# Reciprocal and sigmoid as exponentials of logarithms on ScalarE, two load queues and a new step order in an eight-core macaron block

## The chip, the cores and the metric

The kernel runs on the 8 cores of one Trainium2 chip, one batch row of 1024 tokens by 128 features on each core. The metric is the device time of the slowest core, in microseconds (us). Every core runs the same program on its own data and none waits for another.

## What is computed

Float32 throughout. `_ffn` is a gated sum of 8 experts, and `_attn` a token-shift mixing followed by a recurrence over time:

```python
x = x + 0.5 * ffn(layernorm(x)); x = x + attn(layernorm(x)); x = x + 0.5 * ffn(layernorm(x))

# ffn: scores = x @ gate_w + gate_b, the two best kept (comb), the others 0
h = maximum(x @ w1[e] + b1[e], 0); out = sum_e comb[e] * (h @ w2[e] + b2[e])

# attn: x_sh is x shifted by one token
key, value = mix(x, x_sh, tmk), mix(x, x_sh, tmv)
receptance = sigmoid(x * tmr + x_sh * (1.0 - tmr))
k, v, r = key @ Wk.T, value @ Wv.T, receptance @ Wr.T
q = maximum(u + k_t, w); e1 = exp(-w - q); e2 = exp(u + k_t - q)
a = e1 * a + e2 * v_t; b = e1 * b + e2; wkv_t = a / b
out = (wkv * r) @ Wo.T + bo
```

## The kernel before, in words

The 1024 tokens of a core are four **units** of 256 tokens (two tiles of 128). Each unit goes through the first expert layer (`f` = 0), the attention (L) and the second expert layer (`f` = 1). The recurrence carries from unit to unit, so unit 3's attention comes after that of units 0 to 2. Features lie on the partitions in the attention, tokens in the sums.

All engines walk one list, `ORDER`: a text of steps `name.number`, of which every engine runs, in the order of the text, those that are its own. Semaphores join the engines. There is no scheduler, so the text alone decides what stands behind what on an engine. The number is a unit, or for the expert steps a pair of experts: pair 0 to 15 belong to `f` = 0 (four pairs for each unit) and 16 to 31 to `f` = 1. The names that matter here:

- `stat`, `mom` (VectorE), `rstd` (GpSimd), `norm` (VectorE or ScalarE): a layernorm. `yT`, `y2T` (TensorE) turn it, `hi` (ScalarE) and `lo` (VectorE) split it into two parts.
- `up` (TensorE, 6 matmuls, lines 853 to 857), `relu` (ScalarE, 2 instructions, line 534), `down` (TensorE, 4 matmuls that show as 8 records, line 879).
- `sum` (VectorE, 4 instructions, line 702) weighs a pair's result by `comb` and adds it. For the 8 pairs in `SCALED`, `wa` (ScalarE, 4 instructions, line 496), `fold` and `join` (GpSimd) do this in its place.
- `score`, `sc`, `best`, `comb`, `cs`, `cT`, `cC`, `bias`, `xb`: the gate's scores, the two best, and the bias term to which the sums are added.
- `diff`, `mix_k`, `mix_v`, `mix_r`, `kv` (two matmuls), `dec` (four ScalarE activations: `e2`, `e1`), `scanB`, `scanA` (VectorE scans over time for b and a), `rcp0`, `rcp1` (VectorE reciprocals of b, 128 tokens each, line 750), `tanh` (ScalarE, line 543), `r` (matmul), `wkv`, `wkvr` (line 766), `o` (matmul), `x2` (line 772, the residual sum behind the attention).

The sigmoid comes from tanh: sigmoid(z) = 0.5 + 0.5 tanh(z/2). So `wrh` halves the weights Wr, and `rsum` (a matmul by ones) and `rsumC` form the column of their sums, which `wkvr` adds to the matmul's result while it multiplies it by wkv. A first activation on a dummy column brings ScalarE's function table in.

The loads: the SyncE queue issues x of unit 0, the weights w1 in three pieces, w2 in one, x of units 2 and 3 and the attention weights. ScalarE's queue issues `pack` (small vectors, gate weights), x of unit 1 and b2. Before its first real work TensorE runs 20 records of matmuls on the identity.

## Time and profile before

| | us |
|---|---|
| median of 3 runs | 93.26 (93.1 to 95.8) |
| the profiled execution's own time | 93.16 |
| its span, slowest core (core 5) | 91.3 |
| spans of the 8 cores | 88.6 to 91.3 |

On core 5 TensorE's matmuls are busy for 79.6 us (87% of the span), its weight loads 73.7 (81%), VectorE 74.6 (82%), ScalarE 56.5 (62%) and GpSimd 38.4 (42%). Matmuls are pipelined, so their busy time also holds time in which one ran out with none behind it. The granted TensorE clock was 0.955 of full speed on core 5 in the mean and 1.000 on core 4. The time of an execution is its slowest core's span and some 1.9 us around it (93.16 against 91.3).

### The profile page before, as it was taken

The page shows a single profiled execution, that of the slowest core. Times are in us where ns is not written, and L with a number is a line of the kernel's source. Part 1 is how long each engine was busy: PE and PEld are TensorE (multiplying, and loading weights), DVE is VectorE, ACT ScalarE, POOL GpSimd, SP SyncE. Part 2 cuts the span into 40 slices and gives each one's busy share as a digit, 9 for nine tenths or more (in the row PEclk, how much of TensorE's full clock was granted, in tenths as well). Part 3 has the DMA queues.
Part 4 walks back from the last instruction along what each step waited for, and adds up shares of the span by engine and source line. Part 5 has one row for each costly group of instructions (what it writes and reads, how often), then busy time and mean ns, then how long its engine had stood idle before and what let it go on. Part 6 is the DMA issues. An engine that isn't in the chain of part 4 may idle for free.

```text
span 91.3 us, 2024 instructions; the slowest of 8 cores (88.6 to 91.3 us)
## 1 busy us (share of the span) xinstructions
PE 79.6 (87%) x582; PEld 73.7 (81%) x582; DVE 74.6 (82%) x296; ACT 56.5 (62%) x159; POOL 38.4 (42%) x90
## 2 busy tenths in 40 slices
PE   2958999999999999998799896999989976699840
PEld 2947999999999998997568786899869966599640
DVE  0366482999589999999999899999999997965991
ACT  6013693676876699789829789397954491146300
...
DMA packets 3179, 2.62 MB, mean 29 GB/s; under 512 B 304, under 2 KB 2784, under 8 KB 3168
## 3 DMA queue, kind: packets, MB, share of 16 engines
q1 hardware_dynamic: 2688, 2.23, 7.9%
...
q8 instruction: 5, 0.08, 0.4%
...
## 4 chain that ended last, share of the span: by engine, by line
DVE 30%; PE 29%; issue 15%; POOL 13%; ACT 5%; DMA 5%; DVEq 0%; POOLq 0%
DVE OUT L702 13%; PE O L879 9%; DMA pack<-packed 5%; PE Z L853 5%; PE Z L857 4%; PE Z L854 4%; POOL XA L445 3%; POOL fold L431 3%; PE TR L818 2%; POOL rstd_L L410 2%; DVE X L702 2%; DVE comb L666 2%; DVE XB L677 2%; POOL X1B L450 1%; ACT y_hi L519 1%
## 5 line engine op out<-in xcount | busy, mean ns | idle before, releaser
L879 PE MATMUL O<-w_f,H 128*128 128x128 f32 x252 | 34.3, 282 | 2.7 <-ACT S L496 1.5
L879 PEld LDWEIGHTS O<-w_f,H 128*128 128x128 f32 x252 | 31.3, 195 | 4.4 <-issue 4.3
L534 ACT ACTIVATE H<-Z,pack 128x256 f32<-128x256 f32 x64 | 26.4, 477 | 11.7 <-PE Z L857 11.7
L853 PE MATMUL Z<-y_hi,w_hi 128*128 128x256 f32 x64 | 20.8, 325 | 0.3 <-ACT y_hi L519 0.2
L857 PE MATMUL Z<-y_lo,w_hi 128*128 128x256 f32 x64 | 19.4, 303 | 0.0
L854 PE MATMUL Z<-y_hi,w_lo 128*128 128x256 f32 x64 | 18.8, 294 | 0.0
L853 PEld LDWEIGHTS Z<-y_hi,w_hi 128*128 128x128 f32 x64 | 13.1, 204 | 1.1 <-ACT y_hi L519 1.1
L857 PEld LDWEIGHTS Z<-y_lo,w_hi 128*128 128x128 f32 x64 | 13.1, 204 | 0.6 <-DVE y_lo L631 0.5
L854 PEld LDWEIGHTS Z<-y_hi,w_lo 128*128 128x128 f32 x64 | 13.1, 205 | 0.0
L702 DVE SCALAR_TENSOR_TENSOR OUT<-O,comb,OUT 128x128 f32<-128x128 f32 x42 | 12.6, 344 | 0.6
L702 DVE SCALAR_TENSOR_TENSOR X<-O,comb,X 128x128 f32<-128x128 f32 x36 | 10.2, 342 | 0.2
L496 ACT ACTIVATE S<-O,comb 128x128 f32<-128x128 f32 x32 | 9.1, 373 | 1.9 <-DVE comb L666 1.8
L423 POOL CAST comb_split<-comb 128x32 fp32r<-128x32 f32 x8 | 1.8, 226 | 16.6 <-DVE comb L666 16.6
L431 POOL TENSOR_TENSOR fold<-S 128x256 f32<-128x256 f32 x8 | 6.0, 750 | 5.7 <-ACT S L496 5.5
L519 ACT ACTIVATE y_hi<-TR 128x256 fp32r<-128x256 f32 x8 | 3.1, 384 | 7.0 <-PE TR L818 7.0
L750 DVE RECIPROCAL rcp<-B_ 128x128 f32<-128x128 f32 x8 | 7.2, 928 | 0.0
L410 POOL TENSOR_TENSOR rstd<-var_eps,minus_half 128x2 f32<-128x2 f32 x8 | 6.2, 774 | 0.7
L818 PE MATMUL TR<-ident,Y 128*128 128x128 f32 x16 | 3.3, 286 | 3.0 <-DVE Y L623 2.4
L800 PE MATMUL O<-ident 128*128 128x128 f32 x20 | 4.3, 382 | 1.7 <-POOL ident L394 1.6
L598 DVE BATCH_NORM_STATS2 st<-X 128x6 f32<-128x128 f32 x16 | 3.7, 280 | 2.2 <-DMA X<-x 2.2
L800 PEld LDWEIGHTS O<-ident 128*128 128x128 f32 x20 | 3.9, 287 | 1.9 <-POOL ident L394 1.6
L818 PEld LDWEIGHTS TR<-ident,Y 128*128 128x128 f32 x16 | 1.8, 140 | 4.0 <-DVE Y L623 2.8
...
## 6 DMA issues: line engine op xcount, KB each, us to landing
...
```

The lines of the kernel that those rows point to most:

```text
L410: nc.gpsimd.tensor_tensor(rstd[k][:, here(u)], var_eps[k][:, here(u)], minus_half[:], ALU.pow).then_inc(rstd_made[k], 1)
L431: nc.gpsimd.tensor_tensor(fold[:, n % S_RING], S[:, n % S_RING, 0:UNIT], S[:, n % S_RING, UNIT:2 * UNIT], ALU.add).then_inc(fold_made, 1)
L496: last = nc.scalar.activation(S[:, n % S_RING, at:at + P], o_bank(j)[:, at:at + P], ACT.Copy, scale=comb[f][:, u * TILES + c, e:e + 1])
L534: last = nc.scalar.activation(h_slot(j)[:, toks(k)], z_bank(j)[:, toks(k)], ACT.Relu, bias=b1_col[:, e:e + 1])
L702: nc.vector.scalar_tensor_tensor(out=dst[:, t], in0=out_bank(j, c)[:, k * UNIT + c * P:k * UNIT + (c + 1) * P], scalar=comb[f][:, t, e:e + ...
L750: nc.vector.reciprocal(rcp[:, n], B_[:, n]).then_inc(rcp_made, 1)
L800: nc.tensor.matmul(O[0][:, 0:P], ident[:], ident[:], start=True, stop=True)
L818: last = nc.tensor.transpose(TR[:, c * P:(c + 1) * P], Y[k][:, n], ident[:])
L853: nc.tensor.matmul(z, w1_hi[:, e], y_hi[f][:, toks(u)], start=True, stop=False)
L854: nc.tensor.matmul(z, w1_lo[:, e], y_hi[f][:, toks(u)], start=False, stop=False)
L857: last = nc.tensor.matmul(z, w1_hi[:, e], y_lo[f][:, toks(u)], start=False, stop=True)
L879: last = nc.tensor.matmul(out_bank(j, c)[:, at:at + P], h_slot(j)[:, at:at + P], w2_f[:, PAIR * p + k], start=True, stop=True)
```

## The change

The diff below leaves out the step list but for its first line, and moved waits. What it does:

- **Reciprocal.** `rcp0` and `rcp1` on VectorE go. `lnB` (Ln of b) and `rcp` (Exp of minus that) do a unit's 256 tokens in two ScalarE activations.
- **Sigmoid.** `tanh` goes. `sgE`, `sgL`, `sgX` form exp(-ln(1 + exp(-z))) in three ScalarE activations. With it go `wrh`, `rsum`, `rsumC` and the added column: `wkvr` becomes a plain product of two tensors.
- **Table.** One set with both Exp and Ln is loaded by hand, and no dummy activation runs.
- **Loads.** ScalarE's queue issues the first piece of w1, then `pack`, x of units 1 and 2 and b2. SyncE's issues x of unit 0, the rest of w1, w2 in two pieces, x of unit 3 and the attention weights.
- **Order.** The whole step list is new, with the same 8 pairs on ScalarE (`SCALED` now names experts). On TensorE the wait for a free bank now stands ahead of the other waits of a step. `FILL` and `RSTD_ON_ACT` are empty, so what they switch does nothing. At the start, VectorE's `norm0.0` now stands ahead of the six small instructions on `pack` (`vectors`, `gatew`), behind which it stood before.

```diff
--- before.py
+++ after.py
...
+SYNC_LOADS = ('x.0', 'w1.11', 'w1.23', 'w2.01', 'w2.23', 'x.3', 'att')
+ACT_LOADS = ('w1.00', 'pack', 'x.1', 'x.2', 'b2')
+
+
+
+SCALED = (((), (2, 3), (0, 1, 2, 3), (0, 1, 2, 3)), ((0, 1), (0, 1), (0, 1), ()))
...
-zero.1 zero.0 stat0.0 mom0.0 rstd0.0 vectors.0 gatew.0 norm0.0 w1hi.0 yT0.0 w1lo.0 hi0.0 lo0.0 up.0 w1hi.1 score0.0
...
+zero.0 zero.1 stat0.0 mom0.0 rstd0.0 w1hi.0 norm0.0 vectors.0 yT0.0 gatew.0 w1lo.0 hi0.0 lo0.0 w1hi.1 up.0 w1lo.1
...
+        def load(queue, what):
+
+            name, _, which = what.partition(".")
+            if name == "x":
+                u = int(which)
+                queue.dma_start(X0[:, here(u)], x_t[:, here(u)]).then_inc(x_in[u], 16)
+            elif name in ("w1", "w2"):
+                a, b = int(which[0]), int(which[1])
+                part = slice(a * PAIR, (b + 1) * PAIR)
+                to, of, landed = {"w1": (w1_f, w1, w1_in), "w2": (w2_f, w2, w2_in)}[name]
+                queue.dma_start(to[:, part], of[:, part]).then_inc(landed[a], 16)
+            elif name == "pack":
+                queue.dma_start(pack[:], packed).then_inc(pack_in, 16)
+            elif name == "att":
+                queue.dma_start(att_T[:], att_w).then_inc(att_in, 16)
+            elif name == "b2":
+                queue.wait_ge(b2_zeroed, 1)
+                queue.dma_start(b2_f[0:SPLITS * TILES * E], b2).then_inc(b2_in, 16)
+
+        def piece(name, p):
+
+            parts = [w.partition(".")[2] for w in SYNC_LOADS + ACT_LOADS if w.startswith(name + ".")]
+            return [int(w[0]) for w in parts if int(w[0]) <= p <= int(w[1])][0]
...
         @block.sync
         def _(sp):
-            load(sp, 0)
-            for lo, hi in ((0, 1), (1, 2), (2, 4)):
-                part = slice(lo * PAIR, hi * PAIR)
-                started = sp.dma_start(w1_f[:, part], w1[:, part])
-                started.then_inc(w1_in[lo], 16)
-            sp.dma_start(w2_f[:], w2).then_inc(w2_in, 16)
-            load(sp, 2)
-            load(sp, 3)
-            sp.dma_start(att_T[:], att_w).then_inc(att_in, 16)
+            for what in SYNC_LOADS:
+                load(sp, what)
...
         @block.scalar
         def _(act):
-            act.wait_ge(zeroed, 1)
-            nc.scalar.activation(table_out[:], table_in[:], ACT.Exp)
-            act.dma_start(pack[:], packed).then_inc(pack_in, 16)
-            load(act, 1)
-            act.wait_ge(b2_zeroed, 1)
-            act.dma_start(b2_f[0:SPLITS * TILES * E], b2).then_inc(b2_in, 16)
+            load(act, ACT_LOADS[0])
+            nc.scalar.preload_act_table_set("natural_log_exp_and_others")
+            for what in ACT_LOADS[1:]:
+                load(act, what)
...
-            def receptance(u):
+            def sigmoid_exp(u):
+
                 act.wait_ge(mix_made["r"], nth("mix_r", u))
-                nc.scalar.activation(rec[:, toks(u)], mixed_in["r"][:, toks(u)], ACT.Tanh, scale=0.5).then_inc(rec_made, 1)
+                nc.scalar.activation(rec_log[:, toks(u)], mixed_in["r"][:, toks(u)], ACT.Exp, scale=-1.0).then_inc(rec_exp_made, 1)
+
+            def sigmoid_log(u):
+                if u == 0:
+                    act.wait_ge(columns_set, 2)
+                act.wait_ge(rec_exp_made, nth("sgE", u))
+                nc.scalar.activation(rec_log[:, toks(u)], rec_log[:, toks(u)], ACT.Ln, bias=one_col[:, 0:1]).then_inc(rec_log_made, 1)
+
+            def sigmoid(u):
+                act.wait_ge(rec_log_made, nth("sgL", u))
+                nc.scalar.activation(rec[:, toks(u)], rec_log[:, toks(u)], ACT.Exp, scale=-1.0).then_inc(rec_made, 1)
+
+            def denominator_log(u):
+
+                act.wait_ge(b_made, nth("scanB", u))
+                nc.scalar.activation(log_b[:, toks(u)], B_[:, toks(u)], ACT.Ln).then_inc(log_b_made, 1)
+
+            def reciprocal(u):
+                act.wait_ge(log_b_made, nth("lnB", u))
+                nc.scalar.activation(rcp[:, toks(u)], log_b[:, toks(u)], ACT.Exp, scale=-1.0).then_inc(rcp_made, 1)
...
-            def reciprocal(k):
-                def step(u):
-                    dve.wait_ge(b_made, nth("scanB", u))
-                    n = slice(u * UNIT + k * P, u * UNIT + (k + 1) * P)
-                    nc.vector.reciprocal(rcp[:, n], B_[:, n]).then_inc(rcp_made, 1)
-                return step
-
-            def halve_r(_):
-                dve.wait_ge(att_in, 16)
-                nc.vector.tensor_scalar(r_half_w[:], att_T[:, 2], 0.5, None, ALU.mult).then_inc(r_half_made, 1)
-
-            def take_r_sum(_):
-                dve.wait_ge(r_sum_full, 1)
-                nc.vector.tensor_copy(r_half_sum[:], AT[:, 0:1]).then_inc(r_sum_made, 1)
-
             def receive(u):
-                if u == 0:
-                    dve.wait_ge(r_sum_made, 1)
-                dve.wait_ge(wkv_made, [n for s, n in order if s in ("wkv", "wkvP", "quot")].index(u) + 1)
+                dve.wait_ge(wkv_made, [n for s, n in order if s in ("wkv", "wkvP")].index(u) + 1)
                 dve.wait_ge(r_full, nth("r", u))
-                nc.vector.scalar_tensor_tensor(out=wkvr[:, toks(u)], in0=AT_K, scalar=r_half_sum[:, 0:1], in1=wkv[:, toks(u)],
-                                               op0=ALU.add, op1=ALU.mult).then_inc(wkvr_made, 1)
+                nc.vector.tensor_tensor(wkvr[:, toks(u)], AT_K, wkv[:, toks(u)], ALU.mult).then_inc(wkvr_made, 1)
...
-            def sum_r(_):
-                pe.wait_ge(r_half_made, 1)
-                pe.wait_ge(r_ones_set, 1)
-                bank_free("AT", "rsum", 0)
-                nc.tensor.matmul(AT[:, 0:1], r_half_w[:], r_ones[:], start=True, stop=True).then_inc(r_sum_full, 1)
```

Three places show how the order moves. In each, names are the tensors' and the line numbers are those of the version shown.

**VectorE, unit 0's recurrence.** `B_` and `A_` are b and a, `ev` is e2 times v. Before:

```order
L742 SCALAR_TENSOR_TENSOR B_<-e 128x256
L733 TENSOR_TENSOR ev<-AT,e 128x256
L750 RECIPROCAL rcp<-B_ 128x128 x2
L677 TENSOR_TENSOR XB<-SM,XA 128x256
L742 SCALAR_TENSOR_TENSOR A_<-e,ev 128x256
L702 SCALAR_TENSOR_TENSOR X<-O,comb,XB 128x128 x2
L702 SCALAR_TENSOR_TENSOR X<-O,comb,X 128x128 x2
L643 SCALAR_TENSOR_TENSOR sc_part<-SM,half_bias 128x16
L646 SCALAR_TENSOR_TENSOR sc<-SM,sc_part 128x2x8
L727 TENSOR_TENSOR wkv<-A_,rcp 128x256
L654 MAX best<-sc 128x8 x2
L766 SCALAR_TENSOR_TENSOR wkvr<-AT,r_half_sum,wkv 128x256
```

Now:

```order
L828 SCALAR_TENSOR_TENSOR B_<-e 128x256
L819 TENSOR_TENSOR ev<-AT,e 128x256
L828 SCALAR_TENSOR_TENSOR A_<-e,ev 128x256
L762 TENSOR_TENSOR XB<-SM,XA 128x256
L788 SCALAR_TENSOR_TENSOR X<-O,comb,XB 128x128 x2
L788 SCALAR_TENSOR_TENSOR X<-O,comb,X 128x128 x6
L813 TENSOR_TENSOR wkv<-A_,rcp 128x256
L835 TENSOR_TENSOR wkvr<-AT,wkv 128x256
```

The reciprocals are gone between the two scans, `A_` follows `ev` at once, and `wkvr` reads two tensors.

**ScalarE, the same place.** `e` are the decays, `S` the scaled expert results, `H` the relu's, `Y_L` the layernorm ahead of the attention. Before:

```order
L551 ACTIVATE e<-AT,w_minus_u 128x256
L552 ACTIVATE e<-AT,u_minus_w 128x256
L554 ACTIVATE e<-e 128x256
L556 ACTIVATE e<-e,neg_2w 128x256
L496 ACTIVATE S<-O,comb 128x128 x4
L543 ACTIVATE mixed_r<-mixed_r 128x256
L525 ACTIVATE combT<-SM 128x128
L534 ACTIVATE H<-Z,pack 128x256 x2
L512 ACTIVATE Y_L<-X,shift_L,rstd_L 128x128 x2
L534 ACTIVATE H<-Z,pack 128x256 x4
L539 ACTIVATE yT<-TR 128x256
```

Now:

```order
L592 ACTIVATE rec_log<-mixed_r 128x256
L598 ACTIVATE rec_log<-rec_log,one_col 128x256
L634 ACTIVATE e<-AT,w_minus_u 128x256
L635 ACTIVATE e<-AT,u_minus_w 128x256
L637 ACTIVATE e<-e 128x256
L639 ACTIVATE e<-e,neg_2w 128x256
L582 ACTIVATE H<-Z,pack 128x256 x4
L573 ACTIVATE combT<-SM 128x128
L544 ACTIVATE S<-O,comb 128x128 x4
L560 ACTIVATE Y_L<-X,shift_L,rstd_L 128x128 x2
L602 ACTIVATE mixed_r<-rec_log 128x256
L607 ACTIVATE log_b<-B_ 128x256
L582 ACTIVATE H<-Z,pack 128x256 x2
L611 ACTIVATE rcp<-log_b 128x256
L587 ACTIVATE yT<-TR 128x256
```

Three activations of the sigmoid stand where tanh stood, two of them ahead of the decays. `log_b`, which waits for VectorE's scan, has two relus and the reciprocal's second half behind it.

**VectorE around unit 3's `x2`** (`X<-TR,X1B`), from which the last stage starts. `st` and `mv` are its layernorm's statistics. Before:

```order
L766 SCALAR_TENSOR_TENSOR wkvr<-AT,r_half_sum,wkv 128x256
L702 SCALAR_TENSOR_TENSOR OUT<-O,comb,OUT 128x128 x4
L772 TENSOR_TENSOR X<-TR,X1B 128x256
L598 BN_STATS st<-X 128x6 x2
L607 BN_AGGR mv<-st 128x2 x2
L677 TENSOR_TENSOR XB<-SM,XA 128x256
L702 SCALAR_TENSOR_TENSOR OUT<-O,comb,XB 128x128 x2
L702 SCALAR_TENSOR_TENSOR OUT<-O,comb,OUT 128x128 x2
L623 TENSOR_SCALAR Y<-X,mv,rstd 128x128 x2
L702 SCALAR_TENSOR_TENSOR OUT<-O,comb,OUT 128x128 x4
L631 TENSOR_TENSOR y_lo<-TR,y_hi 128x256
```

Now:

```order
L840 TENSOR_TENSOR X<-TR,X1B 128x256
L751 MATCH_REPLACE comb<-best,sc 128x10 x2
L683 BN_STATS st<-X 128x6 x2
L692 BN_AGGR mv<-st 128x2 x2
L788 SCALAR_TENSOR_TENSOR OUT<-O,comb,OUT 128x128 x4
L708 TENSOR_SCALAR Y<-X,mv,rstd 128x128 x2
L716 TENSOR_TENSOR y_lo<-TR,y_hi 128x256
L762 TENSOR_TENSOR XB<-SM,XA 128x256
```

Behind `x2` now stand a gate's last step and one more group of four sums; the normalization `Y` follows those four and no longer stands behind `XB` and the first sums on it.

## Rows read from the trace of the kernel before

**Rows 1.** All cores: span and mean granted clock.

```profile
core 2: 90.7 us, clock 0.981
core 4: 88.6 us, clock 1.000
core 5: 91.3 us, clock 0.955
```

**Rows 2.** Groups of core 5: busy us, mean ns of one, idle us before.

```profile
L750 DVE RECIPROCAL rcp<-B_ 128x128 f32<-128x128 f32 x8 | 7.2, 928 | 0.0
L534 ACT ACTIVATE H<-Z,pack 128x256 f32<-128x256 f32 x64 | 26.4, 477 | 11.7 <-PE Z L857 11.7
L766 DVE SCALAR_TENSOR_TENSOR wkvr<-AT,r_half_sum,wkv 128x256 f32<-128x256 f32 x4 | 1.9, 476 | 0.0
L543 ACT ACTIVATE mixed_r<-mixed_r 128x256 f32<-128x256 f32 x4 | 1.7, 428 | 0.0
```

**Rows 3.** Windows, core 5: length, busy PE, PEld, DVE, ACT, POOL (x count), clock, DMA, GB/s.

```profile
0.00:7.45 7.45, 4.60 (x23) 4.03 (x23) 2.24 (x15) 2.34 (x5) 3.34 (x18) 1.00 0.56 124
7.45:22.00 14.55, 14.55 (x95) 14.25 (x96) 10.90 (x56) 8.78 (x24) 4.22 (x12) 0.77 0.20 72
22.00:74.50 52.50, 49.18 (x378) 45.01 (x376) 49.60 (x182) 40.40 (x118) 28.33 (x56) 1.00 0.02 5
74.50:89.40 14.90, 11.27 (x89) 10.39 (x89) 11.89 (x47) 4.94 (x14) 2.48 (x6) 1.00 0.06 19
```

**Rows 4.** Windows of core 4, the same stages.

```profile
0.00:6.80 6.80, 5.17 (x22) 4.74 (x22) 2.28 (x14) 2.31 (x5) 3.41 (x18) 1.00 0.71 164
6.80:19.30 12.50, 11.83 (x95) 11.21 (x96) 10.93 (x56) 8.70 (x24) 4.45 (x12) 1.00 0.21 70
19.30:71.80 52.50, 49.13 (x378) 44.94 (x376) 49.60 (x182) 40.34 (x118) 28.38 (x56) 1.00 0.01 4
71.80:86.70 14.90, 11.29 (x89) 10.42 (x89) 11.88 (x47) 4.95 (x14) 2.47 (x6) 1.00 0.06 18
```

**Rows 5.** Timeline of core 5, start: us, us, engine, line, operation.

```profile
1.06 0.42 ACTq L477 DMA_DIRECT2D pack<-packed  x1
...
4.33 0.72 POOL L410 TENSOR_TENSOR rstd<-var_eps,minus_half 128x2 f32<-128x2 f32 x1
...
5.39 0.16 DVE L580 TENSOR_TENSOR u_minus_w<-pack 128x1 f32<-128x1 f32 x1 [1.45 <-DMA pack<-packed]
...
5.88 0.60 DVE L623 TENSOR_SCALAR Y<-X,mv,rstd 128x128 f32<-128x128 f32 x2
...
7.45 0.39 PE L853 MATMUL Z<-y_hi,w_hi 128*128 128x256 f32 x1 [0.25 <-ACT y_hi L519]
```

**Rows 6.** Waits of core 0: total us, times, longest.

```profile
PE Z L853 <- DVE w_lo L576: 0.8, 2, 0.4
```

**Rows 7.** Timeline of ScalarE on core 5: first of four decays, and what follows them.

```profile
52.87 0.47 ACT L551 ACTIVATE e<-AT,w_minus_u 128x256 f32<-128x256 f32 x1 [0.54 <-PE AT L897]
54.31 1.14 ACT L496 ACTIVATE S<-O,comb 128x128 f32<-128x128 f32 x4
```

**Rows 8.** Timeline of VectorE on core 5, tail.

```profile
74.51 0.41 DVE L772 TENSOR_TENSOR X<-TR,X1B 128x256 f32<-128x256 f32 x1
...
77.70 0.59 DVE L623 TENSOR_SCALAR Y<-X,mv,rstd 128x128 f32<-128x128 f32 x2
...
78.21 1.12 DVE L702 SCALAR_TENSOR_TENSOR OUT<-O,comb,OUT 128x128 f32<-128x128 f32 x4
...
83.70 0.42 DVE L677 TENSOR_TENSOR XB<-SM,X 128x256 f32<-128x256 f32 x1 [0.87 <-PE SM L865]
...
88.60 0.73 DVE L702 SCALAR_TENSOR_TENSOR OUT<-AT,comb,OUT 128x128 f32<-128x128 f32 x2
```

**Rows 9.** Windows of core 2 around its clock's fall.

```profile
74.00:76.00 2.00, 0.70 (x7) 0.51 (x5) 1.87 (x7) 0.00 (x0) 0.72 (x1) 1.00 0.00 0
79.00:80.00 1.00, 1.00 (x7) 1.00 (x7) 0.96 (x7) 0.44 (x2) 0.43 (x2) 0.50 0.00 0
```

More of the change, by code:

```diff
@@ new lines @@
+scanB.2 y2.3 down.19 norm1.1 scanA.2 sgX.2 diffP.3 sum.18 yT1.1 r.2 hi1.1 lnB.2 lo1.1 rcp.2 mix_r.3 up.22 wkvP.2
+sum.19 sgE.3 up.21 sgL.3 relu.22 wkvr.2 up.20 store.0 mix_k.3 relu.21 mix_v.3 o.2 kv.3 sgX.3 x2.2 relu.20 stat1.2
+score1.1 dec.3 mom1.2 down.20 rstd1.2 sc1.1 best1.1 comb1.1 down.21 neg1.2 ev.3 wa.20 cs1.1 scanB.3 up.23 scanA.3
+norm1.2 down.22 fold.20 lnB.3 yT1.2 rcp.3 cT1.1 join.20 r.3 hi1.2 cC1.1 lo1.2 relu.23 wkvP.3 bias1.1 up.24 xb1.1
+wkvr.3 score1.2 sum.21 relu.24 up.25 up.27 sc1.2 relu.25 sum.22 o.3 relu.27 down.23 best1.2 x2.3 comb1.2 down.24
@@ L112, in macaron_kernel @@
         "SM": {"score0": "sc0", "score1": "sc1", "cT0": "cC0", "cT1": "cC1", "bias0": "xb0", "bias1": "xb1"},
-        "AT": {"rsum": "rsumC", "kv": "ev", "r": "wkvr"},
+        "AT": {"kv": "ev", "r": "wkvr"},
     }
@@ L347, in freed, with rstd_ready @@
             return EMPTIED_BY[by], nth(by, k)
+        def rstd_ready(k, u):
+            if (k, u) in RSTD_ON_ACT:
+                return rstd_act_made[k], nth(f"rsA{k}", u)
+            return rstd_made[k], [n for s, n in order if s == f"rstd{k}" and (k, n) not in RSTD_ON_ACT].index(u) + 1
         def normed(k, u):
@@ L405, in step @@
                 def step(u):
-                    n = nth(f"rstd{k}", u)
+                    if (k, u) in RSTD_ON_ACT:
+                        return
+                    n = [n for s, n in order if s == f"rstd{k}" and (k, n) not in RSTD_ON_ACT].index(u) + 1
                     pool.wait_ge(moments[k], nth(f"mom{k}", u))
@@ L411, in step @@
                     if (k, u) in NORM_ON_ACT:
-                        mine = [n for s, n in order if s == f"rstd{k}" and (k, n) in NORM_ON_ACT]
                         pool.wait_ge(neg_made[k], nth(f"neg{k}", u))
@@ L508, in step @@
                         return
-                    mine = [n for s, n in order if s == f"rstd{k}" and (k, n) in NORM_ON_ACT]
+                    mine = [n for s, n in order if s == f"shift{k}" or s == f"rstd{k}" and (k, n) in NORM_ON_ACT and (k, n) not in RSTD_ON_ACT]
                     act.wait_ge(shift_made[k], mine.index(u) + 1)
```

210 lines of the change are left out of this document (124 added, 86 removed).

## Prediction

> **What bounds the kernel now.** I first read the spans of all cores, then cut the slowest core and an undisturbed one into stages, and last read the timeline at the start, in the middle and behind unit 3's attention. About 2% (1.9 us) is what a measurement of this kernel can tell from no change.
>
> The spans [rows 1]: core 5, which sets the time, took 91.3 us, core 4 took 88.6. The stages show where the 2.7 us between them lie [rows 3, 4]. The first stage ends with the first matmul on expert weights: 7.45 us on core 5, 6.80 on core 4. The second is the filling of the pipeline: 14.55 against 12.50, with TensorE's granted clock at 0.77 in the mean against 1.00. The third is 52.50 us on both, to the start of unit 3's residual sum, and the fourth is the same again, 14.9 us to the last sum. So core 5's loss is 0.65 us of late start and 2.05 us of a lower clock, and the 67 us behind it are alike.
>
> In the long third stage VectorE is busy for 49.6 of 52.5 us, or 94%: it is the bound there. TensorE's matmuls show 49.2 and its weight loads 45.0; ScalarE shows 40.4 (77%), GpSimd 28.3. This stage is where the change's first half acts. In the fourth stage no engine is full (VectorE 11.9 of 14.9): it is a chain from unit 3's x2 through layernorm, turn, scores and bias to sixteen sums in a row, the last of which starts at 88.60 [rows 8].
>
> The start of core 5 [rows 5]: `pack` was issued at 1.06 and the first instruction that reads it ran at 5.39. The normalization of unit 0 stands behind six such instructions and started at 5.88, although its rstd was there at 4.33 + 0.72 = 5.05. TensorE stood still meanwhile, and its clock fell behind that pause.
>
> **Reciprocal and sigmoid, third stage.** VectorE loses the eight reciprocals, 7.2 us of busy time [rows 2], all of them in this stage. `wkvr` becomes a product of two tensors like x2, 0.41 us [rows 8], in place of 0.476 [rows 2]: 4 x 0.06 = 0.25. One group of four sums moves behind x2: 1.12 for such a group [rows 8]. VectorE is left with 49.6 - 7.2 - 0.25 - 1.12 = 41.0 us.
>
> ScalarE gains 5 activations a unit for the 1 it loses, so 4 x 4 = 16. A tanh of this size took 0.428 [rows 2] and a relu 0.477, but neighbours overlap: the four decays and the step to the next took 54.31 - 52.87 = 1.44 us [rows 7], 0.36 each. I take 16 x 0.36 = 5.8; the ends are 16 x 0.30 = 4.8 if they overlap more and 16 x 0.48 = 7.7 if none does. No row shows an Ln; the nearest are these activations of the same size. Two relus (0.7) and a `wa` (1.1) [rows 7] move behind x2. ScalarE then has 40.4 + 5.8 - 1.8 = 44.4 us and becomes the busiest. TensorE gives 14 records (up.26 and down.24) to the last stage; at the rate of core 4's filling, 11.83 / 95 = 0.125 us each [rows 4], that is 1.7, so its weight loads come to 43.3 and its matmuls to 47.5.
>
> So three engines lie within 4 us of each other, and how long the stage lasts depends on how closely the fullest is packed. VectorE manages 0.94 today. With three near-equal engines handing work around I take 0.92 for ScalarE: 44.4 / 0.92 = 48.3 us, a **gain of 4.2**. The ends are 0.97 (45.8 us, a gain of 6.7) and 0.85 (52.2 us, a gain of 0.3). What hid ScalarE's work until now was its own idle quarter, 12.1 us; that cover is spent by the change, and from here on its waits cost time. What is late next is `relu` for TensorE.
>
> A weighing that the sum does not use: the Trainium skill, "Perfetto Trace Analysis", section "Identifying the Most-Contended Engine", says that matmul busy time is a poor measure for a pipelined TensorE and that the busy share of weight loads is a better one. By the matmuls (47.5) TensorE would be the bound and the gain at most 5.0; by the weight loads (43.3) ScalarE is ahead of it.
>
> The table: one load before, one now, both in ScalarE's idle first microseconds, so nothing. `wrh`, `rsum` and `rsumC` (under half a microsecond on VectorE, two records on TensorE) lie in the second stage, where TensorE is full on core 5 [rows 3]: up to 0.2, taken as nothing.
>
> **Loads and start, first two stages.** The normalization ahead of `vectors` frees up to 5.88 - 5.05 = 0.8 us on core 5, and nothing on a core where `pack` was early (core 4 started at 6.80). Against it, w1's first piece now flows beside x of unit 0, and `pack` stands one place further back on ScalarE's queue. No row prices that; the nearest is `pack` itself, which needed over 4 us on core 5 [rows 5] while core 4 started 0.65 us sooner. Bounds: 0.8 gained, 0.7 lost. I take core 4's start: **0.65 gained**. SyncE's queue loses a w1 piece and x of unit 2 ahead of its later loads; so the later w1 pieces can land sooner, and the wait for w_lo that cost 0.8 us on core 0 [rows 6] can go. b2 goes out last on ScalarE's queue, and is needed only by the first `bias`.
>
> The clock: the fall in core 5's second stage cost 2.05 us. On core 2 it fell after a stretch in which TensorE was busy for 0.70 of 2 us, and ran at half (0.50) soon behind it [rows 9], which explains its 90.7 us. The new order fills that stretch, and the start has a shorter pause, but with 8 cores the slowest one probably still meets a fall somewhere. I keep 1.45 of the 2.05: **0.6 gained**. The ends are 2.05 gained and nothing.
>
> **Order, last stage.** From x2 the normalization starts 77.70 - 74.51 = 3.2 us later today, behind `XB` and two sums [rows 8]. Now it stands behind four sums that fit into GpSimd's time for rstd, about 0.4 sooner. On TensorE six matmuls (up.30) come in between the turn and the scores, 0.7 later, and the bias waits for about the same as before, so 0.1 more. The sum is **0.4 lost**, between 0.5 gained and 1.3 lost. The sixteen sums and the last store stay as they are.
>
> **The sum**, made against the profiled execution's own time, 93.16 us, which is within 0.1 of the median of the runs (93.26): 93.16 - 0.65 - 0.6 - 4.2 + 0.4 = **88.1 us**.
>
> **Rivals.** First, TensorE takes VectorE's place. For: its matmuls show 49.2 of 52.5 us, nearly as full as VectorE, and its waits in the stage are for relu and free banks, which the new ScalarE load makes longer. Against: its weight loads leave 7.5 us. If TensorE keeps its 3.3 us of gaps and adds them to its 47.5 us, the stage is 51.0 (50.8, and 0.2 for the added waits), the gain 1.5, and the time 90.8.
>
> Second, ScalarE's queue blocks: slower than before. `log_b` waits for VectorE's scan, and relus stand behind it; a relu that is late keeps a bank, the next `up` waits, and with it the `down` that VectorE's sums need. A wait at such a crossing is 0.54 us today (the first decay on the value matmul, [rows 7]). Three added crossings a unit (the sigmoid's first on `mix_r`, `log_b` on the scan, and the decays behind the sigmoid) make 12 x 0.54 = 6.5 us that ScalarE cannot hide once it is the bound: 88.1 + 6.5 = 94.6. It decides from 5.1 us of such waits on (slower than before at all), 6.9 for over 2%. Against: today's waits lie in an engine with a quarter to spare, and VectorE, freed by over 7 us, runs its scans earlier.
>
> Third, the two queues don't help. Both flow through the same engines, whose mean share was 0.71 in core 4's first stage already [rows 4]. Then x of unit 0 lands later, TensorE pauses as before, and the fall of the clock stays: the 0.65 and the 0.6 go and up to 0.35 is lost, 89.7. The Trainium skill, "DMA: Bandwidth & Descriptors", section "Issuing engines are not separate DMA queues", says that issuing from several engines saves only the sequencer's issue time; by that rule this rival holds but for the pieces that change their place.
>
> Fourth, closer packing: ScalarE at 0.97 gives 2.5 us more, 85.6. That the change does not do what it says is ruled out by the order of both kernels: one table load, no reciprocal on VectorE, five new activations a unit.
>
> **How the numbers follow.** Forecast, 86.9 to 89.3: 0.42. TensorE as the bound, around 90.8: 0.22. Closer packing, around 85.6: 0.15. The queues: 0.13. Blocking: 0.08. The range reaches from the packed end with a little room, 85.4, to the upper part of the first rival, 91.8; outside lie the blocking case and the edges of two others, under 0.2. Faster by over 2% (under 91.3) are the forecast, the packed case, nearly all of the queues' case and half of the first rival: 0.80. Within 2%: 0.12. Slower: 0.08.
>
> **What would show it.** In the changed kernel's profile: VectorE near 67 us busy, ScalarE near 62, the first expert matmul before 6.9 us, unit 3's x2 some 68 to 70 us into the span, and 15.3 us from there to the last sum. Stage three would show ScalarE over 0.9 busy. The forecast is wrong if ScalarE is below 0.85 there with waits for `B_` in front of `log_b`, if TensorE's matmuls fill the stage, if the first matmul is later than 7.4, or if the clock falls on all cores.

## The result: 96.85 us, slower by 4.1%

The changed kernel took 96.85 us (median of 4 runs, 96.66 to 101.74); the kernel before, on the same chip, 93.18 (4 runs, 92.5 to 95.8). The ratio is 1.041 [1.034, 1.049]; disturbed runs are left out of this and of every ratio below. The forecast of 88.1 and its range (85.4 to 91.8) missed, on the other side of no change. The profiled execution took 96.87, with a span of 95.0 on core 3. The cores after, which answer to [rows 1]:

```profile
core 1: 89.9 us, clock 0.999
...
core 3: 95.0 us, clock 0.958
```

Seven cores show a mean clock of 0.956 to 0.958, and one, core 1, of 0.999. Before, core 4 had met no fall and core 5 one. So there are two comparisons: the slowest with the slowest (core 3 with core 5), and the two cores without a fall (core 1 with core 4). I cut each at TensorE's first expert matmul, at the residual sums `x2` of units 0 to 3 and at the last sum. Length, busy PE, PEld, DVE, ACT and POOL, clock. Core 4 before:

```profile
6.83:38.82 31.99, 31.03 (x249) 29.47 (x249) 28.67 (x121) 24.70 (x72) 14.19 (x31) 1.00 0.09 28
38.82:48.84 10.02, 8.82 (x63) 7.48 (x63) 9.85 (x31) 7.65 (x23) 7.64 (x14) 1.00 0.00 1
48.84:59.94 11.10, 10.06 (x77) 9.34 (x78) 10.73 (x47) 8.39 (x24) 6.07 (x12) 1.00 0.01 1
59.94:71.81 11.87, 11.05 (x85) 9.86 (x83) 11.27 (x40) 8.28 (x25) 4.93 (x11) 1.00 0.05 14
71.81:86.65 14.84, 11.29 (x89) 10.42 (x89) 11.87 (x47) 4.94 (x14) 2.46 (x6) 1.00 0.06 18
```

Core 1 of the changed kernel:

```profile
7.85:41.49 33.64, 31.86 (x258) 30.36 (x258) 28.07 (x117) 26.83 (x79) 15.23 (x33) 1.00 0.07 24
41.49:53.07 11.58, 9.06 (x62) 7.79 (x62) 10.36 (x43) 9.68 (x28) 7.68 (x17) 1.00 0.01 2
53.07:62.62 9.55, 8.46 (x57) 7.34 (x58) 8.80 (x27) 8.37 (x24) 4.31 (x8) 1.00 0.05 14
62.62:72.03 9.41, 9.23 (x73) 8.65 (x72) 7.30 (x32) 8.37 (x25) 4.15 (x8) 1.00 0.01 3
72.03:87.97 15.94, 13.88 (x111) 12.78 (x110) 13.68 (x56) 6.28 (x18) 3.26 (x8) 1.00 0.06 18
```

Core 3, its first two intervals (the other three are as on core 1):

```profile
8.83:43.79 34.96, 34.35 (x258) 33.20 (x258) 27.94 (x118) 26.85 (x79) 15.16 (x33) 1.00 0.05 16
43.79:58.14 14.35, 11.99 (x62) 10.88 (x62) 10.53 (x43) 9.91 (x28) 7.70 (x17) 0.76 0.01 2
```

The slowest core's loss of 3.7 us adds up: start 7.45 to 8.83, +1.4; first matmul to unit 3's `x2` 67.1 to 68.3, +1.2; from there to the last sum 14.8 to 15.9, +1.1. Without a fall of the clock, first matmul to unit 3's `x2` takes 64.2 us after and 65.0 before, and to the last sum 80.1 and 79.8. The gain forecast for the middle is there in two intervals (11.10 + 11.87 = 23.0 to 9.55 + 9.41 = 19.0 us), and is given back: 1.6 us in each of the two intervals ahead, 1.1 behind.

Not all of the slowest core's first interval shows in the clock column. Core 3 took 1.3 us longer there than core 1 (34.96 against 33.64), both at a granted clock of 1.00. From 12 to 14 us core 3 ran 11 matmul records and core 1 ran 20. Cores 3 to 6 stayed at some 5 to 8 records a microsecond until 14 or 15 us and needed 34.6 to 35.1 us for the interval. The others reached some 11 by 12 or 13 us and needed 33.3 to 33.6. Before, the cores that kept their clock were at that pace by 11 us. No run isolates what made it late.

**The start**, core 3 after, which answers to [rows 5]:

```profile
0.72 0.44 ACTq L399 DMA_DIRECT2D w_f<-w  x1
0.73 0.43 SPq L394 DMA_DIRECT2D X<-x  x1
1.20 1.28 ACT L526 ACT_TABLE_LOAD   x1 [1.20 <-PEq L1018]
...
1.23 0.46 ACTq L401 DMA_DIRECT2D pack<-packed  x1
...
4.95 0.49 DVE L683 BATCH_NORM_STATS2 st<-X 128x6 f32<-128x128 f32 x2 [4.09 <-DMA X<-x]
...
6.98 0.60 DVE L708 TENSOR_SCALAR Y<-X,mv,rstd 128x128 f32<-128x128 f32 x2 [1.15 <-POOL rstd L454]
...
7.78 0.16 DVE L665 TENSOR_TENSOR u_minus_w<-pack 128x1 f32<-128x1 f32 x1 [0.19 <-DMA pack<-packed]
...
8.83 0.55 PE L930 MATMUL Z<-y_hi,w_hi 128*128 128x256 f32 x1
```

The statistics on x of unit 0 start at 4.95 (3.8 to 5.1 on the eight cores; before 2.9 to 3.2). Before, ScalarE's first load, `pack`, was issued at 1.06, 0.33 us behind x. Now a weight load is issued in the same moment as x.

**The clock**, core 0 after, windows of 1 and 2 us:

```profile
43.00:44.00 1.00, 0.64 (x6) 0.45 (x5) 0.85 (x5) 1.00 (x4) 0.90 (x2) 1.00 0.00 0
44.00:45.00 1.00, 0.17 (x1) 0.19 (x1) 0.97 (x5) 1.00 (x5) 0.79 (x3) 1.00 0.00 0
45.00:46.00 1.00, 0.59 (x3) 0.20 (x2) 1.00 (x3) 0.84 (x3) 0.86 (x3) 1.00 0.00 0
46.00:47.00 1.00, 0.43 (x2) 0.30 (x2) 1.00 (x2) 0.96 (x3) 0.23 (x1) 0.99 0.03 8
47.00:49.00 2.00, 1.89 (x10) 1.85 (x9) 1.90 (x8) 1.81 (x6) 0.73 (x1) 0.50 0.00 0
```

TensorE (first busy column) has little to do from 43 to 47 us, behind unit 0's `x2` at 41.5; then the clock is at 0.50 until about 54. That is one of its two levels, 1.2 GHz in place of 2.4. The new order has `up.13` to `up.15` done before it; what is left waits. Three waits of core 1 in that stretch (total, times, longest):

```profile
PE SM L942 <- ACT combT L573: 1.2, 1, 1.2
...
PE Z L930 <- ACT y_hi L567: 0.6, 1, 0.6
PE TR L892 <- ACT Y L560: 0.4, 1, 0.4
```

### The profile page after: what moved, and what is told of

Read it like the earlier page. It is cut to its first block and busy times, and to the rows that moved or that the text cites. A ratio compares the mean times of both kernels' runs of the same rounds, so it can differ in the third digit from the quotient of the medians.

```text
span 95.0 us, 2026 instructions; the slowest of 8 cores (89.9 to 95.0 us)
## 1 busy us (share of the span) xinstructions
PE 83.6 (88%) x580; PEld 77.8 (82%) x580; DVE 70.6 (74%) x286; ACT 62.0 (65%) x174; POOL 37.9 (40%) x90
## 5 line engine op out<-in xcount | busy, mean ns | idle before, releaser
L957 PE MATMUL O<-w_f,H 128*128 128x128 f32 x252 | 35.1, 288 | 1.7 <-ACT H L582 0.5
L957 PEld LDWEIGHTS O<-w_f,H 128*128 128x128 f32 x252 | 32.0, 200 | 3.3 <-DVE OUT L788 2.0
L931 PE MATMUL Z<-y_hi,w_lo 128*128 128x256 f32 x64 | 19.4, 303 | 0.0
L930 PEld LDWEIGHTS Z<-y_hi,w_hi 128*128 128x128 f32 x64 | 13.6, 212 | 1.5 <-issue 1.1
L934 PEld LDWEIGHTS Z<-y_lo,w_hi 128*128 128x128 f32 x64 | 13.6, 213 | 0.8 <-DVE y_lo L716 0.8
L788 DVE SCALAR_TENSOR_TENSOR X<-O,comb,X 128x128 f32<-128x128 f32 x36 | 10.3, 342 | 1.2 <-DVE X L788 0.5
L869 PE MATMUL O<-ident 128*128 128x128 f32 x20 | 5.4, 443 | 3.1 <-POOL ident L436 1.6
L869 PEld LDWEIGHTS O<-ident 128*128 128x128 f32 x20 | 4.6, 327 | 3.4 <-DMA X<-x 1.7
L452 POOL TENSOR_SCALAR var_eps<-mv 128x2 f32<-128x2 f32 x8 | 1.8, 220 | 10.1 <-DVE mv L692 10.1
L716 DVE TENSOR_TENSOR y_lo<-TR,y_hi 128x256 fp32r<-128x256 f32 x8 | 3.3, 414 | 2.5 <-ACT y_hi L567 2.4
L500 POOL TENSOR_TENSOR XA<-X,fold 128x256 f32<-128x256 f32 x6 | 4.4, 728 | 0.5
```

The source lines that it names most:

```text
L500: nc.gpsimd.tensor_tensor(flat(XA[f][:, here(u)]), flat(onto[:, here(u)]), part, ALU.add).then_inc(join_made, 1)
L788: nc.vector.scalar_tensor_tensor(out=dst[:, t], in0=out_bank(j, c)[:, k * UNIT + c * P:k * UNIT + (c + 1) * P], scalar=comb[f][:, t, e:e + ...
L869: nc.tensor.matmul(bank[:, 0:P], ident[:], ident[:], start=True, stop=True)
L930: nc.tensor.matmul(z, w1_hi[:, e], y_hi[f][:, toks(u)], start=True, stop=False)
L931: nc.tensor.matmul(z, w1_lo[:, e], y_hi[f][:, toks(u)], start=False, stop=False)
L934: last = nc.tensor.matmul(z, w1_hi[:, e], y_lo[f][:, toks(u)], start=False, stop=True)
```

## Experiments

All times are medians; a ratio is to the kernel before as it ran beside that kernel. "Intervals" are those above, on cores whose clock stayed up: first matmul to `x2` of unit 0, to units 1, 2, 3, to the last sum. Before: 32.0, 10.0, 11.1, 11.9, 14.8 (79.8). After: 33.6, 11.6, 9.5, 9.4, 15.9 (80.1).

### The start and the loads

```
e1   SYNC_LOADS = ('x.0', 'w1.00', 'w1.11', 'w1.23', 'w2.03', 'x.2', 'x.3', 'att')
     ACT_LOADS = ('pack', 'x.1', 'b2')
e5   act.wait_ge(zeroed, 1) ahead of load(act, ACT_LOADS[0])
e6   the loads of e1, behind the table load and the wait for zeroed, as before
e18  before.py:  + w1[0:PAIR] first on ScalarE's queue, x.2 behind x.1 there
```

> The changed kernel with the loads of before (SyncE: x.0, three pieces of w1, w2 whole, x.2, x.3, attention weights; ScalarE: pack, x.1, b2). Theory A (the two queues delay x of unit 0 by 1.0 to 1.9 us and with it the first expert matmul; the order then leaves TensorE idle behind unit 0's attention and its clock falls): the first statistics start at 3.0 to 3.2 us again, the first expert matmul before 7.2, the time falls by 1.2 us to about 95.6, and the clock still falls on most cores near 46 us. Rival C (the start is absorbed later): 96.5 to 97.

> The changed kernel with one wait put back: ScalarE's queue issues its first load (the first piece of w1) only once the identity tile has been zeroed, 1.06 us into the span and no longer at 0.72, at the same moment as x of unit 0 on SyncE's queue. The first runs showed x of unit 0 late (statistics at 3.5 to 4.5) also with pack as ScalarE's first load at 0.72, and on time (3.0 to 3.4) where it was issued at 1.06. Theory E (the head start of 0.34 us decides, not what is loaded): statistics at 3.0 to 3.4, the first expert matmul about 1 us earlier, 95.9 against 96.85. Rival F (the 128 KB piece of w1 beside x decides, whenever it goes out): statistics stay at 4 to 5, 96.8.

> The changed arithmetic and order with the loads of before to the letter: table load first, then pack at 1.06 us behind the wait for the zeroed tile. Theory E: statistics at 3.0 to 3.3, the first expert matmul at 6.8 to 7.1, the pause near 43 to 47 us and the clock's fall remain: 94.6. If the start mattered more than the order: 93 or less.

> This is the kernel before with only the new distribution of the loads: w1's first piece goes out first on ScalarE's queue, ahead of the wait for zeroed and the table load, and x of unit 2 moves to ScalarE's queue behind x of unit 1. Theory of the start (x of unit 0 lands later when another load goes out at the same moment, and pack lands later for standing behind it): the first statistics start at 3.8 to 5.0 us in place of 2.9 to 3.2, the first expert matmul at 7.8 to 8.9 in place of 6.8 to 7.4, with a fall of the clock at 8 to 14 us on some cores, and the time is 1.0 to 2.5 us longer, 94.5 to 96. If the cost at the start comes from the new order of the steps there, first statistics and first matmul stay as in before, and the time is 93 to 93.5.

e1: 94.93, ratio 1.022 [1.007, 1.037]; statistics at 3.5 to 4.4, since `pack` now went out at 0.72. e5: 96.9, 1.050 [1.043, 1.057]; statistics back at 2.9 to 3.7, but the first matmul at 8.4 to 9.5 on five cores: `pack`, behind the piece of w1 on ScalarE's queue and issued at 1.53, was first read at 7.8 (core 4) and 8.2 (core 3). e6: 95.84, 1.033 [1.019, 1.047]; statistics at 3.2 to 3.6, first matmul at 6.8 to 7.7, in the mean of the eight cores 1.2 us sooner than after. e18: 95.15, 1.022 [1.009, 1.035], with statistics at 4.0 to 6.4 and the first matmul at 8.1 to 10.3 on all cores, the intervals behind unit 0 as before. Its core 4:

```profile
0.72 0.45 ACTq L474 DMA_DIRECT2D w_f<-w  x1
0.73 0.42 SPq L362 DMA_DIRECT2D X<-x  x1
...
1.26 0.42 ACTq L477 DMA_DIRECT2D pack<-packed  x1
...
4.58 0.49 DVE L599 BATCH_NORM_STATS2 st<-X 128x6 f32<-128x128 f32 x2 [3.72 <-DMA X<-x]
```

So in the kernel before, the new distribution of the loads costs 2.2% by itself (0.9 to 3.5). In the changed kernel the start shows the same delay, but the size of its cost is not settled: the ratios with the loads given back (1.022 in e1, 1.033 in e6) have intervals that overlap with that of 1.041. There are two delays: the load issued beside x delays x, even where it is the small `pack` (e1), and `pack` further back delays what reads it (e5).

### The clock

```
e2   FILL = {'bias0.3': 5, 'yT1.0': 2, 'up.16': 3}, the fill ahead of the wait for combT
e7   e6 with the fill of e2
e8   e6, with  up.14 down.15  behind mom1.0;  cC0.3 relu.14  behind dec.1;  down.14  behind bias0.3
e14  before.py, identity matmuls: 2 ahead of up.0, 3 ahead of up.1, 5 ahead of the wait of yT1.3;
     the waits for a free bank stand ahead of them
e15  e8, FILL = {'up.0': 2, 'up.1': 3}
```

> The changed kernel with ten matmuls on the identity added where TensorE waits near 44 to 48 us: 5 ahead of bias0.3, 2 ahead of yT1.0, 3 ahead of up.16, each into the bank that the step is about to overwrite. Theory A: the clock does not fall near 48 us on any core, 2.7 us come back, about 94.2. Rival D (the fall is not tied to that pause, or the added matmuls push the steps behind them back by as much): the clock falls on most cores, 96.5 to 97.5.

> e6 with five steps of the order moved: up.14, relu.14, down.15 and down.14 of the first expert layer's last unit go behind unit 0's x2 (up.14 and down.15 behind mom1.0, relu.14 behind dec.1, down.14 behind bias0.3), and cC0.3 right behind dec.1. Theory A (the new order spends TensorE's work before unit 0's x2 and has none for the chain behind it): x2 of unit 0 about 1.2 us earlier, no second with TensorE under a third busy near 43 to 47, no fall of the clock there: 91.5 to 92.5. Rival: the pause is set by ScalarE's queue and moves along, 94.6.

> This is the kernel before with ten identity matmuls added on TensorE: two ahead of up.0 and three ahead of up.1, where it waits for w_lo, and five between the turn bank's release and the wait for unit 3's normalization, where it stood still for 1.47 us and three cores lost 1.5 us to a lower clock. If falls of the clock behind those pauses are what separates the slowest core (span 91.3) from the undisturbed (88.6), the cores come to spans of 88.6 to 89.6, at most one with a fall, and the time is about 91.5 against 93.2 (ratio 0.98). If the falls come from something else, the time stays at 93 to 94.5, with the added matmuls' 0.5 us at the start on top.

> This is e8_work_held_back with two identity matmuls ahead of up.0 and three ahead of up.1. In e8 four cores met a fall of the clock at 8 to 16 us behind a pause for weights (1.4 to 2 us), and ended at 89.3 to 91.5 us where the others ended at 86.9 to 87.9. If the fill holds the clock, all cores end at 87.3 to 88.5 and the time is about 91.5; if the pauses are longer than the fill, one or two cores still fall and the time is 93 to 94. The clean cores lose up to 0.5 us by the fill.

e2: 94.89, ratio 1.006 [1.001, 1.012]. All eight cores show 0.998 to 1.000 and the second interval is 12.3 us in place of 14.3. The changed kernel with ten useless matmuls is 2 us faster: the pause as the cause of the fall is shown. e7 puts the same fill on top of the loads of before and was expected at 92.6; it took 94.87 (93.74 to 95.42). It has no fall behind unit 0's `x2` (second interval 12.3), but two cores meet one near the start, with first intervals of 35.3 and 36.0. e8, which keeps real work for that stretch, has no fall there on any core and intervals of 32.9, 12.2, 9.6, 9.4, 15.9, but falls at 8 to 16 us on four cores behind waits of 0.9 to 1.5 us for `w_lo`, and its 94.27 (91.66 to 95.41) is too spread for a ratio. e15 takes those away: 92.92, 0.997 [0.991, 1.002]. It is the changed kernel without its two faults, loads and clock, and is no faster than before. e14 does the same for the kernel before: 92.24 (12 runs, 91.34 to 92.86) beside 93.34 (22 runs, 91.69 to 96.91), ratio 0.998 [0.993, 1.004]. The ratio stays at 1, while the spread of the runs shrinks from 5.2 to 1.5 us, and the profiled execution has all cores at a clock of 0.991 to 1.000 where before three stood at 0.955 to 0.981. So the changed kernel does not pass the kernel before even where both have their pauses filled (92.92 beside 92.24).

### The arithmetic and the order, apart

```
e3   the new arithmetic in the order of before, loads as in e1: sgE sgL sgX where tanh stood, lnB and rcp where rcp0 and rcp1 stood
e4   before.py with the new ORDER: tanh at sgX, rcp0 at lnB, rcp1 at rcp
e9   e3 without sgL and sgX (r reads Exp(-r))
e10  e3 with the loads of before, sgE behind mix_r, sgL later, lnB and rcp behind hi1 of the next unit
```

> The arithmetic of the change alone, in the order and with the loads of before: sgE, sgL, sgX stand together where tanh stood, lnB where a unit's first reciprocal stood and rcp where its second stood; wrh, rsum and rsumC left out. Theory A (the order is at fault, not ScalarE's new work): VectorE is freed of 7 us, faster than before, about 91. Rival B (five activations on an in-order queue hold relus and banks back wherever they stand): 94 or more.

> The new order alone, with the arithmetic and the loads of before: tanh where sgX stands, the two reciprocals on VectorE where lnB and rcp stand, and wrh, rsum, rsumC ahead of b2lo. Theory A: the pause of TensorE near 44 to 48 us is there without any Ln, and VectorE has its 7 us back on top: 97 to 101, with the clock's fall on most cores. Rival B: without ScalarE's added work the new order is no worse than the old, 92 to 94.

> This is e3_arith_only (the new arithmetic in the order of before) with two of the sigmoid's three activations left out in each unit, the Ln and the last Exp, so the receptance product reads Exp(-r) instead of the sigmoid. The hazard and number of all other steps stay. Theory A: in the order of before the new arithmetic loses because ScalarE works through its queue in order and y_hi, which the next attention scores and y_lo need, stands behind five activations. Then eight activations of 0.36 us less take most of their 2.9 us off the intervals between the residual sums: from 12.3 and 12.0 us to about 11.3 and 11.1, first expert matmul to last sum from 83.4 to about 80.5 us, a time near 93.5 against the 98.4 of e3. Theory B: TensorE's own work sets the pace, and ScalarE's is beside it: intervals stay within 0.3 us of e3's, time 96 to 98.

> The order and the loads of before to the letter, the new arithmetic as in e3, but the five activations placed singly: the sigmoid's Exp straight behind mix_r, its Ln one or two ScalarE steps later, and for units 1 to 3 log_b and rcp behind y_hi of the next first-half unit rather than ahead of it. Nothing is left out. Theory A (the queue's order on ScalarE makes e3 slow): the 4.4 us that VectorE's y_lo waited for y_hi in two intervals go, the intervals come to 10.5, 11.4 and 11.3 us, and with the loads of before the time is near 92.0, better than before if the reciprocals' 7 us on VectorE count at all. Theory B (TensorE or the sheer amount of ScalarE's work sets the pace): little changes, 12.0 and 12.0, time about 96.

| | time, ratio | intervals | sum |
|---|---|---|---|
| e3, arithmetic only | 98.42, 1.036 [1.020, 1.053] | 33.4, 10.8, 12.3, 12.0, 14.9 | 83.4 |
| e4, order only | 99.3, 1.055 [1.045, 1.065] | 35.0, 12.9, 11.1, 9.5, 16.1 | 84.6 |
| e9 | 94.88, 1.021 [1.004, 1.038] | 32.4, 10.2, 11.3, 11.6, 14.9 | 80.4 |
| e10 | 96.09, 1.039 [1.020, 1.058] | 32.6, 11.1, 11.6, 11.9, 14.9 | 82.1 |

By the intervals each half alone is worse than both together (83.4 and 84.6 us against 80.1). By the whole times only the order alone is clearly so: the ratio of e3, which also has `pack` issued beside x and its statistics at 3.5 to 4.5, can't be told from 1.041. My first theory, that the order alone was at fault, falls with e3. In the order of before VectorE loses 7.2 us of work and waits for ScalarE in its place: its `y_lo` waits 5.3 us in all for `y_hi` on core 4, and did not wait there before but at the start. ScalarE in e3, core 4, then the wait of VectorE's `y_lo` in the same stretch:

```profile
56.74 0.40 ACT L591 ACTIVATE rec_log<-mixed_r 128x256 f32<-128x256 f32 x1
57.17 0.51 ACT L597 ACTIVATE rec_log<-rec_log,one_col 128x256 f32<-128x256 f32 x1
57.71 0.42 ACT L601 ACTIVATE mixed_r<-rec_log 128x256 f32<-128x256 f32 x1
58.03 0.40 ACT L610 ACTIVATE rcp<-log_b 128x256 f32<-128x256 f32 x1
58.34 0.36 ACT L566 ACTIVATE y_hi<-TR 128x256 fp32r<-128x256 f32 x1
```

```profile
58.74 0.42 DVE L715 TENSOR_TENSOR y_lo<-TR,y_hi 128x256 fp32r<-128x256 f32 x1 [3.03 <-ACT y_hi L566]
```

e9 leaves out eight such activations (2.9 us at 0.36) and first matmul to last sum falls by 3.0: there ScalarE's work lies on the path about one for one. Placed otherwise (e10), the three intervals behind unit 0 gain 0.5 us on e3's, where I expected 1.9: `y_lo` still waits 2.3 and 0.6 us in the last two, after 3.0 and 1.4. So the amount on ScalarE's queue is shown to cost time in that order; that the places of the five steps do is not.

### What sets the pace in the new order

```
e11  e8 without sgL and sgX
e12  e8 without the third product of every up (w_hi times y_lo)
e13  e8 without lnB and rcp (wkv = A_ * B_)
e17  e12 and e13 together
e16  e8 with wa.20 and down.22 behind hi1.2, fold.20 and join.20 behind cC1.1
```

> This is e8_work_held_back (new order with four steps moved, loads of before) with the same two activations left out per unit as in e9 (the receptance product reads Exp(-r)). If ScalarE's queue bounds the new order as well (theory A), first expert matmul to last sum falls from 80.0 by about 2 us to 78, and the intervals behind unit 0's sum from 12.2, 9.6, 9.4 to 11.5, 8.9, 8.7. If TensorE's work bounds it (theory B, busy 72.9 of 80.0 us there), it stays within 0.6 us of 80.0, and the time within 1% of e8's 94.3 except for falls of the clock, which may come oftener where TensorE waits more.

> This is e8_work_held_back with the third product of every up matmul left out (w_hi times y_lo), 64 matmuls of 128x256 at about 0.11 us each, some 7 us of TensorE's 72.9. Theory B (TensorE's work bounds the new order): first expert matmul to last sum falls from 80.0 by 3 to 6 us, most of all in the filling ahead of unit 0's sum (32.9 to about 30), and the intervals follow. Theory A (ScalarE's queue): under 1 us is gained; and in both cases a TensorE with more pauses may meet more falls of the granted clock, which is then read from the windows and taken out by comparing cores without one.

> This is e8_work_held_back with log_b and rcp left out in every unit: wkv is A_ times B_, with the wait on the scan in place of the wait on rcp. As much ScalarE work goes as in e11 (two activations of a unit), and there nothing changed. Chain theory: log_b and rcp (0.31 and 0.44 us) lie on the chain of work between unit 2's and unit 3's sum, the sigmoid's two activations did not; so the last interval falls from 9.4 to about 8.7 us, and first expert matmul to last sum from 80.0 to about 79.0. Amount theory (VectorE's 8.8 and 7.3 us of work and its waits for matmul results set it): intervals stay within 0.1 us, as in e11.

> This is e8_work_held_back with both e12's and e13's cuts: the third product of every up matmul left out (w_hi times y_lo) and log_b and rcp left out (wkv is A_ times B_). Each cut alone left the last interval at 9.4 us. If two chains of the same length run side by side there (one over ScalarE, one over TensorE), both together shorten it: by the smaller of 0.75 us and the third products of the four to six ups in it (0.11 us each, two to a pair, so 0.9 to 1.3), to about 8.7 us; the interval before it, 9.6, may fall by less, to 9.3. If a third thing holds them (VectorE's own order of sums), it stays at 9.4 and 9.6.

> This is e8_work_held_back with four steps of unit 3's stretch moved: the scaling copies wa.20 (1.14 us on ScalarE) from ahead of norm1.2 to behind y_hi of the same unit, and with them down.22, which needs their bank, and fold.20 and join.20, which read them. Nothing is left out. Chain theory: norm1.2, log_b, rcp and y_hi start 1.1 us sooner, the interval from unit 2's to unit 3's sum falls from 9.4 to 8.6 us at most and the tail keeps its 15.9; XB of unit 1 may now wait for the late join and give back some tenths. Amount theory: no change beyond 0.1 us, or a loss.

| | intervals |
|---|---|
| e8 | 32.9, 12.2, 9.6, 9.4, 15.9 |
| e11 (93.71, no ratio) | 33.2, 12.1, 9.6, 9.4, 15.9 |
| e12 (94.15, 1.019 [1.007, 1.030]) | 32.2, 12.2, 9.6, 9.4, 16.3 |
| e13 (94.29, no ratio) | 32.9, 12.2, 9.6, 9.4, 15.9 |
| e17 (94.52, 1.022 [1.008, 1.036]) | 32.1, 12.2, 9.6, 9.4, 16.3 |
| e16 (96.09, 1.022 [1.010, 1.034]) | 32.9, 12.2, 9.6, 10.9, 16.4 |

None of these cuts moves the intervals between units 1 and 3: not ScalarE's sigmoid, not its reciprocal, not a third of TensorE's first products, not the last two at once. The filling ahead of unit 0 answers to TensorE's work (0.7 us), and the last interval gets 0.4 us longer by the same cut, which no run explains. The chain of what released what shows why the others stay. e8, core 0, between the sums of units 2 and 3:

```profile
61.55 0.44 DVE X L839
...
63.60 0.38 DVE comb L750 x3
...
64.00 1.14 ACT S L543 x4
65.15 0.76 ACT Y L559 x2
65.91 0.32 ACT log_b L606
...
66.24 0.42 ACT rcp L610
66.66 0.08 ACT y_hi L566
```

TensorE in the same kernel turns the tile for `y_hi` almost as late:

```profile
65.25 1.11 PE L956 MATMUL O<-w_f,H 128*128 128x128 f32 x8
66.19 0.38 PE L891 MATMUL TR<-ident,Y 128*128 128x128 f32 x2
```

e13, core 5, where the reciprocal is gone; its place is taken by TensorE, which has no gap:

```profile
62.58 1.99 PE O L954 x16
...
65.28 0.95 PE O L954 x8
66.23 0.23 PE TR L889 x2
...
66.48 0.13 ACT y_hi L566
```

In e17 the third way is left: `down.22` waits for the bank that the scaling `wa.20` empties, the turn for `y_hi` stands behind `down.22` on TensorE, and VectorE's `y_lo` waits 1.36 us, as it does in e8. e17, core 0, first the scaling on ScalarE (it ends at 64.44), then the chain, then VectorE:

```profile
63.30 1.14 ACT L543 ACTIVATE S<-O,comb 128x128 f32<-128x128 f32 x4
```

```profile
64.50 1.16 PE O L951 x8
65.66 0.23 PE TR L889 x2
```

```profile
60.84 0.42 DVE L837 TENSOR_TENSOR X<-TR,X1B 128x256 f32<-128x256 f32 x1
...
66.33 0.42 DVE L713 TENSOR_TENSOR y_lo<-TR,y_hi 128x256 fp32r<-128x256 f32 x1 [1.36 <-ACT y_hi L566]
67.08 0.42 DVE L759 TENSOR_TENSOR XB<-SM,XA 128x256 f32<-128x256 f32 x1 [0.32 <-PE SM L936]
```

`XB`, the first instruction behind that knot, starts 6.2 us after unit 2's `x2` here (67.08 - 60.84) as in e8. Moving the scaling away (e16) frees that place: on core 2 `y_lo` starts 4.75 us behind unit 2's `x2` and no longer 5.48 (e8). But GpSimd's fold and join now come late, `XB` waits 2.2 us for them, `wkv` stands behind them, and 1.5 us are lost.

So one chain runs through e8, e12, e13 and e17 alike, and no cut touched it: `x2`, statistics, scores and `comb` on VectorE, `wa.20` on ScalarE (its end is 3.6 us behind `x2` in e8 and e17), `down.22` and the turn on TensorE, `y_hi`, and behind it `y_lo`, `combT` and `XB`. Behind `wa.20` ScalarE's own way (norm, `log_b`, `rcp`) is as long: in e8 the two end at 66.66 and 66.57. My theory of two chains was right about those last 1.5 us, and wrong in expecting a gain from e17: what e12 and e13 leave out lies beside this chain. It explains the last interval between `x2`s; I did not read the one before it in this way. VectorE's own work was left out in no run of this group. In e8 it has no wait over 0.2 us from `x2` to 65.67, nor from 67.78 to the next `x2` at 70.95. That its own work sets the pace in these stretches is a rival that no run tests.

## Why the prediction was wrong

**Third stage, 4.2 us gained: the step that failed.** Its busy times were good for two engines. A window of the same kind on core 1 (20.3 to 72.03, 51.7 us long) holds 44.1 us of ScalarE (forecast 44.4) and 47.7 of TensorE's matmuls (47.5), but 45.3 of VectorE (41.0). What failed is the 0.92 that I took for how full the fullest engine gets: ScalarE is busy for 0.85 of it, TensorE for 0.92 and VectorE for 0.88. That number had no row; it was carried over from VectorE's 0.94 [rows 3], when one engine led by far. 0.85 was my lower end, and the 0.3 us that it promised is near the 0.8 that came (65.0 to 64.2). With three engines level the length is set by a chain between them, which no busy share measures: leaving out work of ScalarE and TensorE changed nothing in the intervals it runs through (e11, e12, e13, e17).

On the slowest core the forecast missed by 8.75 us in all: 2.05 at the start, 6.0 from the first matmul to unit 3's `x2` (forecast 4.8 less, with the clock's 0.6; measured 1.2 more) and 0.7 behind it.

**Start, 0.65 us gained: wrong sign.** It was 1.4 us lost on the slowest core. Moving the normalization ahead of the six instructions on `pack` did work as described (on core 3 it starts at 6.98, before the first of them at 7.78), but x itself is late. That is my third rival's mechanism, held at 0.13 and priced at up to 0.35 us of loss; with the loads restored the first matmul came back by 1.2 us (e6), and the loads alone cost 2.2% in the old kernel (e18). The Trainium skill, "DMA: Bandwidth & Descriptors", section "Issuing engines are not separate DMA queues", which the prediction named, says that transfers issued by different engines run on the same 16 DMA engines and interleave, and that a second issuing engine saves issue time only. The traces agree that nothing more is saved, and put a price on it: x, with a second load issued in the same moment, was first read 0.7 to 2.0 us later, core by core.

**Clock, 0.6 us gained: wrong sign.** After, no core shows the fall at 8 to 14 us that core 5 had before, though cores 3 to 6 reach the pace of the others only at 14 or 15 us (see the result). The stretch that I named is filled too: no core falls in the last stage, where cores 2 and 6 did before and lost 1.6 us each. But a new fall came behind unit 0's `x2`, of 2.7 us, on seven cores of eight. I did not ask which stretch the new order takes TensorE's work from. Of the conditions under which I called the forecast wrong, two came true nearly to the letter: a first matmul later than 7.4 and a fall of the clock on all cores (seven).

**Tail, 0.4 us lost: right sign, too small.** It was 1.1. I had counted one group of four sums as moving behind `x2` for the third stage, at 1.12 us, but not as lengthening the last one. VectorE there has 32 sums where it had 28, and 13.7 us of work where it had 11.9. A gain in one stage by moving work to the next is none; my sum booked it as one. That those four sums make the 1.1 us is argued from the work counted: TensorE's matmuls there grew too, from 11.3 to 13.9 us, and no run moves either back.

**The rivals.** The second (ScalarE's in-order queue blocks, at 0.08, 94.6 us) described what happens in the old order with the new arithmetic (e3, e9), at 3.6 us, half of the 6.5 I priced, though not at `log_b`'s wait for the scan but at `y_hi` behind the activations. In the new order leaving out either part of ScalarE's added work gives nothing back between units 1 and 3 (e11, e13); both parts at once were not left out. The first (TensorE as the bound, at 0.22) is right only in the filling, by 0.7 us (e12).

Left open: why the first interval takes 0.9 us more in e8 than before, without TensorE's pause and with the old loads; e12 puts TensorE's part at 0.7 us, and no run takes the rest apart. Open too is the second interval, 10.0 us before, 11.6 after and 12.2 in e8. With the last stage's 1.1 us these two take back what the third and fourth gain. So where e15 loses its gain is shown, but for the first two intervals not why.
